# A group's border in a fused convolution, attention and expert kernel: the order of contraction, projection, products and side work

**Trace summary.** The page is one execution under the profiler, slowest core; times in us unless marked ns, Lnnn a source line. Parts: engine busy times, 40 slices in busy tenths (PEclk is TensorE's granted clock), DMA queues, the critical chain, the costliest instruction groups (busy, mean ns, idle before and its releaser), DMA issues.

```text
span 1409.4 us, 51050 instructions
## 1 busy us (share of the span) xinstructions
PE 1051.8 (75%) x22444; PEld 841.8 (60%) x22444; DVE 839.1 (60%) x1612; ACT 772.9 (55%) x1424; POOL 680.0 (48%) x640
## 2 busy tenths in 40 slices
PE   4575868777877689977867699978867799684390
PEld 3454656565576568844656588754765688444290
DVE  5767576746767555576576655576775654335211
ACT  2776676666763647664755356664654565121160
POOL 2664555654445844466355734484447542301204
PEclk9697989889996989997987899987968999865595
DMA  7302131220002226411103236311021354101662
GB/s 169 85 23 52 63 52 63 52 78 23 22 23 70 73 71 187 142 50 37 37 17 97 80 112 176 106 46 28 25 77 49 99 171 134 39 21 35 217 195 58
DMA packets 150526, 111.11 MB, mean 79 GB/s; under 512 B 44011, under 2 KB 131876, under 8 KB 149796
## 3 DMA queue, kind: packets, MB, share of 16 engines
q1 hardware_dynamic: 146210, 99.47, 25.5%
q0 software_dynamic: 4096, 8.40, 2.1%
HBM read 84.17 MB, written 23.66 MB: 77 GB/s over the span
## 4 chain that ended last, share of the span: by engine, by line
PE 51%; DVE 21%; POOL 8%; ACT 7%; issue 7%; DMA 5%; SPq 1%; POOLq 0%; DVEq 0%; ACTq 0%
PE ps L830 11%; PE ps L814 9%; PE ps L1059 6%; PE ps L1072 5%; PE ps L838 4%; DVE asb L1531 3%; POOL sorted_rows L666 3%; POOL ysb L705 2%; DVE xsb L1508 2%; DVE ysb L1522 2%; DMA ring<-in_L_ffn_W 2%; DVE region L1756 2%; PE ps L964 2%; PE ps L965 2%; ACT xsb L1201 2%
## 5 line engine op out<-in xcount | busy, mean ns | idle before, releaser
L705 POOL TENSOR_TENSOR ysb<-ysb,rw 128x576 f32<-128x576 f32 x300 | 337.8, 1147 | 392.5 <-DVE ysb L1522 392.4
L814 PE MATMUL ps<-xsb,ysb 64*64 64x96 f32 x11008 | 327.7, 269 | 82.0 <-ACT asb L1219 23.6
L814 PEld LDWEIGHTS ps<-xsb,ysb 64*64 64x64 f32 x11008 | 275.7, 149 | 148.8 <-issue 75.5
L1201 ACT ACTIVATE xsb<-xsb,pick 128x576 f32<-128x576 f32 (+1 forms) x480 | 337.5, 753 | 5.2
L1531 DVE COPY asb<-ps 128x768 f32<-128x768 f32 (+1 forms) x211 | 219.4, 1043 | 126.8 <-PE ps L830 107.3
L694 POOL TENSOR_TENSOR ysb<-rw,count 128x576 f32<-128x576 f32 (+1 forms) x150 | 175.7, 1171 | 91.9 <-PE ps L814 91.0
L830 PE MATMUL ps<-asb,vd 32*32 32x258 f32 x8192 | 186.0, 394 | 18.5 <-issue 11.4
L1210 ACT ACTIVATE osp<-ps 128x258 f32<-128x258 f32 x128 | 43.0, 443 | 238.3 <-PE ps L830 238.3
L830 PEld LDWEIGHTS ps<-asb,vd 32*32 32x32 f32 x8192 | 126.2, 104 | 67.2 <-issue 34.6
L1284 ACT ACTIVATE region<-ps,b_col 128x128 f32<-128x128 f32 x368 | 104.9, 371 | 96.3 <-PE ps L1059 96.3
L1508 DVE TENSOR_TENSOR xsb<-rw,ps 128x576 f32<-128x576 f32 (+1 forms) x150 | 108.3, 722 | 51.0 <-PE ps L814 50.2
(11 more groups left out here) (236 smaller groups left out, 1224.8 us busy)
## 6 DMA issues: line engine op xcount, KB each, us to landing
ring<-in_L_ffn_W SPq DMA_DIRECT2D x154, 256.0 KB, 3.4
vd<-group_values SPq DMA_DIRECT2D x128, 128.0 KB, 2.7
asb<-in_L_ffn_W SPq DMA_DIRECT2D x30, 256.0 KB, 4.6
set_rows<-ring SPq DMA_DIRECT2D x4, 1376.0 KB, 5.0
rw<-set_rows SPq DMA_DIRECT2D x30, 172.0 KB, 2.5
group_values<-region SPq DMA_DIRECT2D x32, 128.0 KB, 3.7
region<-sorted_rows SPq DMA_DIRECT2D x8, 512.0 KB, 5.7
expert_rows<-region SPq DMA_DIRECT2D x8, 512.0 KB, 4.4
```

The lines of the kernel that those rows point to most:

```text
L705: pl.tensor_tensor(ysb[:, ch % DEPTH, 0:sets, u, :], ysb[:, ch % DEPTH, 0:sets, NU - 1, :], rows_of(ig)[:, 2 + u, first:first + sets].rear ...
L814: last = pe.matmul(ps[64 * j:64 * j + 64, bank + i, NV * GRID * q:NV * GRID * (q + 1)], ysb[rows, ch % DEPTH, col, :, :].rearrange("p u y ...
L1201: act.activation(xsb[:, ch % DEPTH, 0:sets, v, :], xsb[:, ch % DEPTH, 0:sets, NV - 1, :], ACT.Relu, bias=pick[:, v:v + 1], scale=-1.0).the ...
```

**Starting point.**

| what | value |
|---|---|
| time, median of 3 | 1410.98 us (1410.01 to 1414.44) |
| the profiled execution: time, span | 1411.58 us, 1409.4 us |
| TensorE (PE) busy | 1051.8 us, 75% |
| VectorE (DVE) busy | 839.1 us, 60% |
| ScalarE (ACT) busy | 772.9 us, 55% |
| GpSimd (POOL) busy | 680.0 us, 48% |
| chain that ended last | PE 51%, DVE 21%, POOL 8%, ACT 7%, issue 7%, DMA 5% |
| mean granted clock of TensorE | 0.85 |

**Task.**

```python
x = x + conv(gn(x))          # deformable convolution, 8 groups of 32 channels, 9 samples a token
t = to_tokens(x)
t = t + attn(ln(t))          # 8 heads, a softmax over the tokens, 32 slices
t = t + ffn(ln(t))           # top 2 of 8 experts, 128 -> 512 -> 128

# inside conv, for each image and group:
samp = gather(y0, x0) * (wy0 * wx0)[..., None] + gather(y0, x0 + 1) * (wy0 * wx1)[..., None] \
     + gather(y0 + 1, x0) * (wy1 * wx0)[..., None] + gather(y0 + 1, x0 + 1) * (wy1 * wx1)[..., None]
out = einsum('bhwgkc,bhwgk->bhwgc', samp, weights)
return out.reshape(b_, h_, w_, G * C) @ out_w + out_b
```

**Patch.** Three moves. TensorE at the first slot of a group runs `contract(ig - 1)` ahead of `project(ig - 2)`. At the second slot it makes the slot's products first, then waits for `conv_added`, and then does the slot's side work. VectorE does the `conv_add` of the first slot at its end, behind the distances, the ramp and the take.

```diff
@@ TensorE @@
-                if at == 1 and ig >= 2:
-                    pe.wait_ge(s.conv_added, ig - 1)
-                elif at == 3 and g == 0 and ig:
+                if at == 3 and g == 0 and ig:
                     pe.wait_ge(s.conv_added, ig)
-                side(b, slot)
+                if at != 1:
+                    side(b, slot)
                 if at == 2 and g == 0 and ig:
                     wait_for_banks(b, slot + 1)
                     project(ig - 1)
...
                 products(n)
                 if at == 0 and ig:
+                    contract(ig - 1)
                     if ig >= 2 and (ig - 1) % G:
                         wait_for_banks(b, slot + 1)
                         project(ig - 2)
-                    contract(ig - 1)
+                elif at == 1:
+                    if ig >= 2:
+                        pe.wait_ge(s.conv_added, ig - 1)
+                    side(b, slot)
@@ VectorE @@
                 side(ig // G, n % SLOTS)
-                if at == 0 and ig >= 2 and (ig - 1) % G:
-                    conv_add(ig - 2)
-                elif at == 2 and ig and ig % G == 0:
+                if at == 2 and ig and ig % G == 0:
                     conv_add(ig - 1)
...
                 if not lifted(n):
                     take(n)
+                if at == 0 and ig >= 2 and (ig - 1) % G:
+                    conv_add(ig - 2)
```

**Effect.** Slower: a run takes 1.8% more time than it did.

The change makes the kernel slower: 1438.02 us (median of 8 runs, 1432.43 to 1443.64) against 1411.73 us of the kernel before in 8 runs. The ratio is 1.0178, with a 95% interval of 1.0152 to 1.0204, about 25 us. The profiled execution took 1441.38 us, with a span of 1439.2 us, 29.8 us more than the span before; this pair of traces is 3.5 us further apart than the medians (26.3 us).

What follows compares the result with a forecast made beforehand. It took TensorE, busy 75% of the span, as mostly setting the end. Its terms, -10.7 + 10.8 + 3 + 10.5 - 7 = +6.6 us, took 1411.0 to about 1417 us, between 1405 and 1426.

Steps and rivals of the forecast that it cites:

- the wait of the contraction for the last takes: At group borders, contraction first meets the old group's last take without a projection between: 0.1 us each, 3 us in all.
- The wait of the products for ScalarE's copies of the contraction: Where the second slot has no side work, the projection covers 13 waits of 0.92 us: a gain of 10.7 us.
- The wait for the add: Products (0.89 us) cannot cover VectorE's add (about 1.2 us) after the projection: 0.4 us idle at 27 borders, 10.8 us.
- Side work of two slots standing together: Second slot's side work directly before the third's: 0.7 us at 5 borders in each of 3 images, 10.5 us.
- The router's wait: At the router's border, the 0.68 us wait grows by about 0.9 us without products in between.
- VectorE's ramps coming earlier: Distances and ramps come 1 to 3 us earlier, mostly off the path; 7 us credited, with losses the attention's chains absorb.
- The way to the other side: A third of 42.3 us waits for takes falls, giving about 1403 us; faster by over 0.3% had chance 0.2.

**Why the prediction was wrong.**

The prediction said slower, and named the waits that make it so, but it put the time at 1417 us with a top of 1426; measured were 1438.02 us, a loss of about 26 us where 6 were forecast. The side was right, the size was not. Two steps failed most: the wait of the contraction for the last takes, priced at 3 us, measured 10.6 us, and TensorE's busy time, which the sum left as it was, grew by 10.3 us, with more of it at the low clock.

The main cause, as the runs show it: at a border of groups the old order let one engine's latency be covered by another piece of TensorE's work, and the new order takes that cover away where the second slot has side work. With the new order kept only at the 11 borders where the second slot has none, the kernel takes 1405.58 us, ratio 0.9960 (0.9937 to 0.9982); so all of the loss comes from the other 20. In the two traces TensorE's idle time at the borders grew by 29.1 us, and the spans by 29.8 us. The largest single piece is the wait for VectorE's add behind the projection: 14.4 us in the trace after, 1.0 us before; splitting the add into halves, so that it ends earlier, brought the changed kernel from 1438.02 to 1426.92 us.

Term by term, with the change of the two traces beside what was forecast:

- The wait of the products for ScalarE's copies of the contraction, now covered by the projection: -10.7 us forecast, -6.6 measured. The cover works at the borders that waited before, but at the first border of each image, which has no projection, a new wait of about 1 us appeared. The prediction saw this and put it under the side work.
- The wait for the add: +10.8 us forecast (0.4 us at 27 borders), +13.4 measured (0.49 us each). The mechanism was right.
- Side work of two slots standing together: +10.5 us forecast, +8.4 measured. The router's wait rose from 0.68 to 1.11 us and not by the forecast 0.9 us: before, ScalarE had 1.36 us of the contraction's copies to do just ahead of the copy that the router waits for; after, those are long done and ScalarE is idle for 2.86 us ahead of it. With this part alone in the kernel (projection still first) it took 1434.67 us, most of it because the wait for the copies then shows at all 31 borders (29.6 us).
- The wait of the contraction for the old group's last takes: +3 us forecast, +10.6 measured. This step failed, by 7.6 us. It was sized by a mean border, 0.1 us. At slot 30 of the three later images and at slot 20 of the second, the take or copy that the contraction needs ends late; at slot 30 VectorE has the attention's work ahead of it. TensorE stood still for 2.1 to 2.3 us there after the products, and these four borders make 8.5 us of the 10.6. At slot 30 of the fourth image the projection (3.05 us, from 1011.64) and the end of the take (1014.76) showed it in the trace before. With projection first again at three of these borders the waits there fell from 7.0 to 0.5 us and the kernel took 1430.09 us; the ratios, 1.0151 against 1.0178, overlap in their intervals, so that this wait costs its full size is not shown.
- TensorE's busy time: no term forecast, +10.3 us measured for the same instructions, since 292 us of it lie at the low clock and 269 us before. At the borders the contraction runs 11.4 us longer (mean granted clock 0.92 over the 31 contractions, 0.98 before): mostly it now begins before the clock is back at 2.4 GHz, and next to the router, in two images, the clock had come back and fell again in the contraction's first microsecond, behind the new wait of 2.3 us. The projection, later and so at the full clock, takes 10.4 us less, so this exchange is nearly even. Products and side work at the borders take 3.9 us more, and everything outside the borders 5.4 us more. Part of the 10.3 us may be this pair's own: the profiled pair has granted clocks of 0.852 and 0.841, while the medians are 0.848 over 13 runs of the kernel before and 0.842 over 10 of the changed one.
- Gaps inside the contraction and small waits at the borders: no term forecast, +3.0 and +0.3 us measured.
- VectorE's ramps coming earlier: -7 us credited; TensorE's idle time outside the borders fell by 9.6 us. That this is due to the ramps is not shown. With the 5.4 us of busy time named above, the time outside the borders changed by -4.2 us. The way to the other side, that a third of the products' 42.3 us of waits for takes would go, did not come true: they fell to 35.9 us, and the contraction's own waits for takes rose from 6.9 to 18.1 us.

The forecast terms sum to +6.6 us, the measured ones to -6.6 + 13.4 + 8.4 + 10.6 + 10.3 + 3.0 + 0.3 - 9.6 = +29.8 us, the difference of the spans. Of the 23.2 us between the two sums, 7.6 are the wait for the takes, 10.3 the busy time, 4.1 the copies and 2.6 the add.

Each half of the change alone is no better: contraction first with the side work in its old place took 1441.55 us, with the wait for the add grown to 36.3 us. Neither the place of the side work nor the order of contraction and projection is the culprit by itself.

**What to carry to other kernels.**

A reorder that covers one wait uncovers whatever the moved piece had covered, so list for every piece the wait that ends behind it, border by border and not by the mean: four borders, at three of which VectorE had extra work in its queue, made 8.5 of the 10.6 us here. A short, constant wait for a neighbour engine (0.49 us here) can be taken away by releasing that engine after half of the work (the kernel took 1426.92 us with the add in two halves, 1438.02 us without), and an order that pays at some places of a loop and costs at others can be chosen for each place from the program's own schedule.

**What the runs showed of the hardware.**

A low clock falls on whatever TensorE does next, so a reorder moves its cost. After idle time of 4.14 us the granted clock was at 1.2 GHz, and the projection that ran then took 3.05 us (2.05 us elsewhere). At slot 50 of the second image the projection took 3.09 us and the contraction 5.72 us of busy time before; after, with the contraction first, 2.05 us and 7.23 us.

A shorter stop can come before a fall too. At slot 30 of the third and fourth image, after 2.3 us of idle time, the contraction began at 2.4 GHz and the clock fell in its first microsecond; in the fourth image it took 7.22 us, against 5.40 us of busy time at the full clock. At slot 20 of the second image, after 2.12 us of idle time, the clock stayed at 1.00 through the contraction. What decides between the two is open.

A contraction of 256 small matmuls has gaps that the profile gives to no releaser (`issue`): 11.4 us in all before, 13.2 us after, up to 1.5 us at one place. They differ in length between borders that run the same instructions in the same order, but not in place: counting all of TensorE's instructions in order of time, 26 of the 29 gaps before (10.7 us) and all 24 after stand at the 193rd or 194th of a block of 256. The profile's queue 8 (kind `instruction`) moves packets of 16,384 bytes, about one for each such block (178 on the page, for 179 blocks), and every one of these gaps ends 1.2 to 1.6 us after such a packet has been moved. So the gaps go with the loading of the program's code; what makes one 0.2 us and another 1.5 us long is open.
